# Order of VectorE and ScalarE work in the first and last cross-attention head, a split low-part subtraction, and fewer filler matmuls at the norm behind

**Profiler page.** How to read it: one execution, slowest core, us unless ns; L and a number is a source line. 1 busy time by engine, 2 the same in 40 slices (tenths; PEclk the granted TensorE clock), 3 DMA queues, 4 the chain that set the end, 5 groups by cost and what they waited for, 6 DMA issues and landing times.

```text
span 619.6 us, 9301 instructions
## 1 busy us (share of the span) xinstructions
PE 608.4 (98%) x3180; PEld 497.4 (80%) x3180; DVE 515.7 (83%) x733; ACT 418.4 (68%) x548; POOL 11.7 (2%) x24
## 2 busy tenths in 40 slices
PE   8999999999999999999999999999999999999997
PEld 7789999998885788888888888586666788888886
DVE  5776666666798999999999997898767999999996
ACT  4745554546465988888888885566465887787873
POOL 1000000000500000000000000000000000000000
PEclk9999999999999999999999999999999999999999
DMA  8942222201943899999999999676635799999990
GB/s 325 336 167 85 85 85 85 85 1 43 382 158 140 323 350 350 359 350 364 351 345 361 357 356 341 265 276 226 245 135 203 285 345 376 355 367 354 359 370 20
DMA packets 26661, 160.53 MB, mean 259 GB/s; under 512 B 3344, under 2 KB 3472, under 8 KB 10768
## 3 DMA queue, kind: packets, MB, share of 16 engines
q1 hardware_dynamic: 26496, 159.99, 69.4%
q10 hardware_dynamic: 144, 0.26, 0.2%
HBM read 159.97 MB, written 0.26 MB: 259 GB/s over the span
## 4 chain that ended last, share of the span: by engine, by line
PE 88%; DVE 6%; ACT 2%; DMA 2%; issue 2%; DVEq 0%; ACTq 0%
PE PS L454 23%; PE PS L456 23%; PE PS L455 22%; PE PS L945 4%; PE PS L844 2%; PE PS L542 2%; DVE ring_low L1471 2%; PE PS L882 2%; DMA spare<-in_mask 1%; PE PS L1020 1%; PE PS L717 1%; PE PS L918 1%; PE PS L477 1%; ACT pr L1129 1%; PE PS L567 1%
## 5 line engine op out<-in xcount | busy, mean ns | idle before, releaser
L1471 DVE TENSOR_TENSOR ring_low<-ring,high 128x2048 fp32r<-128x2048 f32 (+1 forms) x139 | 278.5, 2022 | 4.4 <-ACT high L1076 3.4
L1076 ACT CAST high<-ring 128x2048 fp32r<-128x2048 f32 (+1 forms) x137 | 230.6, 1712 | 13.3 <-PE PS L456 6.6
L454 PE MATMUL PS<-high,nTl 128*128 128x512 f32 x296 | 116.5, 394 | 0.5 <-DVE ring_low L1471 0.5
L456 PE MATMUL PS<-ring_low,nTh 128*128 128x512 f32 x296 | 115.5, 390 | 0.0
L455 PE MATMUL PS<-high,nTh 128*128 128x512 f32 x296 | 115.2, 389 | 0.0
L454 PE MATMUL PS<-high,hTl 128*128 128x512 f32 x182 | 76.5, 420 | 0.0
L456 PE MATMUL PS<-ring_low,hTh 128*128 128x512 f32 x182 | 71.6, 394 | 0.0
L455 PE MATMUL PS<-high,hTh 128*128 128x512 f32 x182 | 71.3, 392 | 0.0
L454 PEld LDWEIGHTS PS<-high,nTl 128*128 128x128 f32 x296 | 55.6, 188 | 12.5 <-DVE ring_low L1471 0.6
L456 PEld LDWEIGHTS PS<-ring_low,nTh 128*128 128x128 f32 x296 | 55.6, 188 | 11.7
L455 PEld LDWEIGHTS PS<-high,nTh 128*128 128x128 f32 x296 | 55.6, 188 | 11.3
(11 more groups left out here) (300 smaller groups left out, 983.9 us busy)
## 6 DMA issues: line engine op xcount, KB each, us to landing
ring<-in_w SPq DMA_DIRECT2D x64, 1024.0 KB, 4.8
ring<-in_gu SPq DMA_DIRECT2D x33, 1024.0 KB, 7.0
ring<-in_dn SPq DMA_DIRECT2D x33, 512.0 KB, 6.6
ring<-in_wq SPq DMA_DIRECT2D x8, 1024.0 KB, 4.8
ring<-in_wo SPq DMA_DIRECT2D x8, 1024.0 KB, 4.8
qk_sb<-in_qk SPq DMA_DIRECT2D x8, 640.0 KB, 3.8
vo_sb<-in_vo SPq DMA_DIRECT2D x8, 640.0 KB, 3.9
ring<-in_in_w SPq DMA_DIRECT2D x4, 1024.0 KB, 8.1
```

The source lines that it names most:

```text
L454: mm(dst, sl, mh, start=start, stop=False, **kw)
L456: return mm(dst, sh, ml, start=False, stop=stop, **kw)
L1076: nc.scalar.copy(high[:, c % HIGHS, 0:n], ring[:, c % SLOTS, 0:n]).then_inc(hi_ready, 1)
L1471: return V.tensor_tensor(dst, src, hi.bitcast(F32), ALU.subtract)
```

**Timings so far.**

- median of 3 runs: 621.68 us (621.09 to 622.68)
- the profiled execution: 621.41 us, span 619.6 us
- TensorE matmul busy: 608.4 us (98%)
- VectorE busy: 515.7 us (83%)
- ScalarE busy: 418.4 us (68%)
- GpSimd busy: 11.7 us (2%)
- chain that ended last: TensorE 88%, VectorE 6%, ScalarE 2%, DMA 2%, issue 2%
- granted TensorE clock: 0.9 of full or more in each of 40 slices

**Task.**

```python
# x: [2, 64, 512], ctx: [2, 1024, 256]
x = x + xattn(layernorm(x), ctx, mask)          # 16 query heads, 8 key/value heads, width 128
x = x + mamba_moe(layernorm(x))                 # state-space mixer, then 8 experts
x = x + attn_moe(layernorm(x))                  # causal attention, then 32 experts + a shared one

# xattn
q, k, v = x @ Wq, ctx @ Wk, ctx @ Wv
attn = softmax(where(mask, q @ k.T / sqrt(128), -inf))
out  = (attn @ v) @ Wo
# start of the mixer
zxbcdt = rmsnorm(x) @ in_proj_w.T               # 512 -> 2 * 1024 + 2 * 64 + 16
z, xBC, dt = split(zxbcdt, ...)
```

**Patch.** In head 0 ScalarE makes the high part of the transposed probabilities of batch 1 ahead of the second half of the context's high part; VectorE makes their low part ahead of the second half of the context's low part, and the low part of the next head's projected queries after both; TensorE waits for the first half of the context's parts ahead of the first half of the mix, and for the second ahead of the second. In head 7 ScalarE makes the high part of the transposed probabilities of batch 0 ahead of the exponential of batch 1. VectorE's subtraction for row 1 of the mixer's input weights, 1,024 columns after the last output copy, becomes two of 512 columns, the first directly after the head. The fillers at the norm go from 12 to 8.

```diff
@@ TensorE, head 0
             x_mix_full(0, 1)
+            pe.wait_ge(LO["cx"], 1)
+            x_mix(0, 1, 0)
             pe.wait_ge(LO["cx"], 2)
-            x_mix(0, 1, 0)
             x_mix(0, 1, 1)
             x_coT(0, 0)
@@ TensorE, the norm
-            keep_warm(12, PS[:, 1, :])
+            keep_warm(8, PS[:, 1, :])
             to_features(N_BANKS[2], nrm, norm_ready, 3)
@@ ScalarE, head 0
             cx_high(1, 0)
             x_copies(1, 2)
+            x_pT_high(0, 1)
             cx_high(1, 1)
-            x_pT_high(0, 1)
             vo_high(0)
@@ ScalarE, head 7
             x_oT_high(XKV - 2)
+            x_pT_high(XKV - 1, 0)
             x_exp(XKV - 1, 1)
-            x_pT_high(XKV - 1, 0)
             vo_high(XKV - 1)
@@ VectorE
                 else:
-                    in_low(0)
+                    in_low(0).then_inc(LO["in1"], 1)
                     x_coT(j, 0)
                     x_co(j, 1)
 
-            def in_low(k):
+            def in_low(k, part=slice(0, DI)):
                 dve.wait_ge(H["in"], k + 1)
-                low(ring_low[:, C_IN + k, 0:DI], ring[:, C_IN + k, 0:DI], high[:, k, 0:DI]).then_inc(LO["in1"], 1)
+                return low(ring_low[:, C_IN + k, part], ring[:, C_IN + k, part], high[:, k, part])
@@ VectorE, head 0
             cx_low(1, 0, 1).then_inc(LO["cx"], 1)
-            x_qp_(1)
+            x_pT(0, 1)
             cx_low(1, 1, 2).then_inc(LO["cx"], 1)
             x_recip(0, 1)
-            x_pT(0, 1)
+            x_qp_(1)
             x_co(0, 0)
             vo_low(0)
             x_co(0, 1)
@@ VectorE, head 7
             x_head(XKV - 1, False)
+            in_low(1, slice(0, DI // 2))
             x_coT(XKV - 1, 1)
             x_oT(XKV - 1, x_last)
-            in_low(1)
+            in_low(1, slice(DI // 2, DI)).then_inc(LO["in1"], 1)
```

**Forecast.** The prediction took TensorE, 98% busy, as the bound, so only its few gaps could give time: 0.8 + 0.65 + 0.58 = 2.03 us, taking 621.7 to 619.7 us, range 618.9 to 621.0.

**Effect.** Run time stayed within half a per cent, down by 0.34%.

The changed kernel takes 619.53 us (median of 7 runs, 619.09 to 620.64), against 621.73 us (median of 7, 621.09 to 622.68) for the kernel before: ratio 0.9966, 95% interval 0.9955 to 0.9977. The profiled execution has a span of 617.6 us (before 619.6).

A forecast was written before the change was run, and what follows sets the result against it.

The forecast's parts named there:

- 0.8 us in head 0: Mix of batch 1: TensorE's 1.41 us gap goes, but VectorE, losing its 0.84 us wait, then sets the pace; 0.8 us gained.
- 0.65 in head 7: Copy ahead of the exponential: low part done in time, mix starts at 147.22 instead of 147.87, 0.65 us gained.
- 0.58 at the norm: Subtraction split, half ending by 159.4: statistics start when TensorE finishes the projection, 159.75 instead of 160.33, 0.58 us gained.
- its two likely outcomes: Whole kernel: faster by over 0.3%, chance 0.53, or within 0.3%, chance 0.44; slower had 0.03.
- The fillers: Norm: 12 fillers last 2.84 us and would hold TensorE past the earlier norm; 8 end in time.
- The feared fall of the granted clock: Projections behind the norm: fewer fillers, longer idling, clock halves, two 3.7 us stretches lengthen, about 623.5 us; slower had chance 0.03.
- All of it handed on: Stages behind the three gaps wait for TensorE, so the whole 2.03 us reaches the end.

**Why the prediction was right.**

**The time.** The prediction said 619.7 us, 2.0 us off, as the sum of three separate gaps of TensorE: 0.8 us in head 0, 0.65 in head 7, 0.58 at the norm. Measured were 619.53 us after 621.73, and in the traces the three stretches became 0.85, 0.57 and 0.53 us shorter, 1.95 us together. The interval of the measured gain, 0.23 to 0.45%, lies on both sides of the 0.3% that the prediction drew between its two likely outcomes, so the runs do not decide between these; the three lengths are what bears the forecast out. The cause of the outcome: TensorE is 98% busy, and the change moves work of VectorE and ScalarE out of the way of the few places where it waited. Each part undone alone brings its own stretch back, and no other: with head 0's old order 10.26 us in place of 9.42, with the old order in head 7 15.13 in place of 14.55, with the subtraction in one piece 15.22 in place of 14.70.

**Head 0: 0.8 us of a wait of 1.41.** The step was that VectorE, with 0.84 us of idle time ahead of the scaling of batch 1's output, would set the pace once that idle time was gone. It held. TensorE's wait of 1.41 us before the mix became none, but its wait before the next transposes grew from 0.35 to 1.08 us. A subtraction of 0.60 us added for VectorE lengthened head 0 of the changed kernel from 9.42 to 10.02 us and left that of the kernel before at 10.27, where it only used up 0.60 of VectorE's 0.84 us. The gain was VectorE's spare time, not TensorE's wait.

**Head 7: 0.65 us predicted, 0.57 measured.** With the copy ahead of the exponential, the mix came 0.65 us sooner behind the head's first transposes (2.79 us in place of 3.44), as forecast. The step that was too large is that all of it is handed on; 0.57 us reached the end of the head. Between the transposes of batch 1 and those of batch 0's output 0.19 us went back (3.93 us in place of 3.74), after the transposes themselves had come another 0.10 us sooner. The 0.19 us lie at the first two matmuls of batch 1's mix, which start at 150.31 and 150.54, each about 0.1 us more behind its forerunner than the 0.12 us usual in the mix. The first needs batch 1's low part, which VectorE starts at 149.58, right behind the value weights' subtraction of 148.04 to 149.53, so that subtraction is the likely limit; no run took it apart. The exponential, 0.96 us after the start of the copy now ahead of it, was still in time for its transposes.

**The norm: 0.58 us predicted, 0.53 measured.** The statistics were to start as soon as the last projection was done, with half of the 2.02 us subtraction, put at about 1 us, ended before. That size was wrong. The first piece took 0.68 us and the second, the one ahead of the statistics, 1.49 us. It ends at 158.58, so the statistics (158.50; in the kernel before too they start 0.07 us ahead of the subtraction's end) still follow VectorE's subtraction and not TensorE's last projection matmuls, which end at 158.40. The 0.53 us are what the subtraction there lost, 2.02 - 1.49. At 1 us the second piece would have ended about 0.3 us ahead of the projection, which is why an error of 0.5 us in its length cost only 0.05 us of the forecast.

**The fillers.** That 12 fillers would hold TensorE past the earlier norm was right in kind. With 12 of them and the split kept, the norm took 14.97 us, between 14.70 with 8 and 15.23 before: 0.27 of the 0.53 us depend on removing them. Before the run their price was put at 0.5 us; the norm's second half, which arrives while they run, gives part of it back. Removing them without the split gave nothing (15.22 us). The feared fall of the granted clock did not come: the granted clock reads 1.00 of full from the norm through the projections behind it (mean of the whole run 0.999), and TensorE's 0.41 us of idle time had no sequel in the projections behind, 3.74 us both before and after.

**All of it handed on.** The stages behind the norm took 444.65 us after 444.82, and between 444.65 and 444.99 over eight traces, so nothing shows up against them. The six-head loop is less clear. It took 111.42, 111.75 and 111.61 us in the three traces with head 0's old order, and 111.82 to 112.17 in the five with the new one. One iteration, from one head's transposes of batch 0's output to the next head's, takes 17.90 to 18.34 us. How long the first one takes follows how long ScalarE waits in it for a head's query weights to land: it took 17.91 us with a wait of 0.42 us (the kernel before), 18.08 with 0.65, 18.20 with 0.77 (the changed kernel) and 18.34 with 0.91. This wait was 0.42, 0.65 and 0.73 us in the traces with the old order of head 0 and 0.72 to 0.91 us in those with the new. Whether the new order brings some 0.3 us of later weights, or chance does, stays open: the interval of the measured gain, 1.4 to 2.8 us, has room for such a loss beside the 1.95 us found.

**What to carry to other kernels.**

The wait that a profile shows for the bottleneck engine is not what its removal pays. Here a wait of 1.41 us gave 0.85 us, one of 0.48 us gave 0.57, and the norm gave 0.53 us though TensorE showed no wait there at all, as filler matmuls covered it. Ask which engine becomes the limit a few instructions on, and read how long that one idles there now: in head 0 it was 0.84 us, for a gain of 0.85. Where a chain waits behind a long side job of another engine, cutting the job so that one part fits into an earlier wait makes room, and any fillers tuned to the old wait have to shrink with it, as here the smaller piece alone gave half and fewer fillers alone nothing. When the expected gain is smaller than the spread of the whole time, stretches between marks of the timeline (0.02 us here) tell parts apart that the times (0.6 us) can't.

**What the runs showed of the hardware.**

VectorE's subtraction of 512 columns with both operands in SBUF took 0.68 us beside GpSimd's memset, the same as with GpSimd idle (the extra subtraction in head 0), but 1.49 us beside GpSimd's own subtraction. The 1,024 columns took 1.22 us alone and 2.02 in the kernel before, beside GpSimd's subtraction. So a cut in two is not a cut in half there: the second half alone took 1.49 of the former 2.02 us. The extra time is 0.8 us at either size (1.49 - 0.68 and 2.02 - 1.22), not a share of the work. GpSimd's own instructions show where it goes. The four of the changed kernel, of which the second starts at 156.74 and the fourth at 159.67, then its third alone, then the third of the kernel before:

```profile
155.50 5.43 POOL L439 TENSOR_TENSOR ring_low<-ring,high 128x512 fp32r<-128x512 f32 x4
...
157.99 1.71 POOL L439 TENSOR_TENSOR ring_low<-ring,high 128x512 fp32r<-128x512 f32 x1
...
159.28 2.25 POOL L439 TENSOR_TENSOR ring_low<-ring,high 128x512 fp32r<-128x512 f32 x1
```

GpSimd's first, second and fourth last 1.25 to 1.29 us. VectorE's subtraction starts 0.90 us ahead of GpSimd's third in both traces and ends 0.59 us (before the change 1.12 us) after that start, 0.1 us less than it takes alone, and GpSimd's third is longer than its neighbours by 0.4 us (before the change 1.0 us). That looks like each waiting for the other in turn and not like both going at a lower rate; no run moved GpSimd's work, so it is a reading of the traces.

The Trainium skill's GPSIMD Engine Reference, section Specifications, says that GpSimd's SBUF interfaces are shared with VectorE, with contention for VectorE instructions of two SBUF inputs; the traces agree, 1.49 against 0.68 us. GpSimd's memset did not disturb, 0.68 us beside it.

The start of the kernel varies by 1.0 us between traces (22.42 to 23.42 us up to head 0's first context subtraction). All of that is there before TensorE's first query projection. The shortest start (the changed kernel) and the longest (the changed kernel with head 7 put back):

```profile
5.87 0.60 PE L471 MATMUL PS<-ident,nrm 128*128 128x128 f32 x4
6.30 0.83 PE L477 MATMUL PS<-ident 128*128 128x128 f32 x6
6.97 1.95 PE L512 MATMUL PS<-nT,qk_sb 128*128 128x128 f32 x16
...
6.03 1.06 PE L471 MATMUL PS<-ident,nrm 128*128 128x128 f32 x4
6.88 1.25 PE L477 MATMUL PS<-ident 128*128 128x128 f32 x6
7.96 1.95 PE L512 MATMUL PS<-nT,qk_sb 128*128 128x128 f32 x16
```

From the transposes to the projection it is 1.10 us in one and 1.93 us in the other, for the same matmuls. The first matmuls of every trace follow each other slowly, 4 or 5 rows in half a microsecond, and later ones 6 or 7 rows; this turn comes at about 5.5 us in the changed kernel and at about 7.5 us in the other. The granted clock reads 1.00 of full in both stretches, so the profile does not show the cause. From the first projection's start to the context subtraction it is 15.43 to 15.50 us in seven of the eight traces, and 15.86 in the kernel before, where VectorE waits 0.41 us for the mask. The start is the largest single source of spread found in the traces, and half as large as the effect of the whole change.
